# Local attention: softmax sums on VectorE, PSUM banks dealt out anew, two layernorm operations on PSUM operands

## The edit

The exponentials no longer write sums; VectorE adds up each row of 64 exponentials ahead of the reciprocal. The norms get bank 5 to themselves; V and `hidden` move to bank 3, which the second half of the values shares. TensorE's waits follow the banks: `project_v` and `hidden` now wait for the evacuation of the latest values, `values` waits for that of V and for `gated`. In the feed-forward layernorm `gains` falls away: the variance goes to other columns of bank 7, so the centred values stay in PSUM, and one operation multiplies them by gain and `rstd`, from PSUM into PSUM; the bias is then added from PSUM. The lists of stages stay as they were, but for `gains`.

```diff
-        B_NORM, B_SCORE, B_V, B_WO, B_FFN = 2, 4, 5, 6, 7
-        B_VALUES = B_NORM, B_NORM + 1
+        B_V, B_SCORE, B_NORM, B_WO, B_FFN = 3, 4, 5, 6, 7
+        B_VALUES = B_V - 1, B_V
...
             def project_v(n):
+                    if before["values"]:
+                        e.wait_ge(s_oev, before["values"])
...
             def norms(n):
-                if before["values"]:
-                    e.wait_ge(s_oev, before["values"])
-                before["norms"] += 1
+                if n:
+                    e.wait_ge(s_ln, n)
...
             def values(n):
-                e.wait_ge(s_ln, before["norms"])
-                if before["values"]:
-                    e.wait_ge(s_oev, before["values"])
+                if n:
+                    e.wait_ge(s_oev, n)
+                e.wait_ge(s_vev, before["project_v"])
+                if before["hidden"]:
+                    e.wait_ge(f_gu, 3 * before["hidden"])
...
             def variance(f):
-                e.wait_ge(f_xg, f + 1)
-                e.matmul(PS[:, B_FFN, 0:HALF], MEAN, c2[:, :], start=True, stop=True).then_inc(f_var, 1)
+                e.wait_ge(f_sq, f + 1)
+                e.matmul(PS[:, B_FFN, HALF:2 * HALF], MEAN, c2[:, :], start=True, stop=True).then_inc(f_var, 1)
...
             def hidden(f):
                 e.wait_ge(s_vev, before["project_v"])
+                if before["values"]:
+                    e.wait_ge(s_oev, before["values"])
...
             def exps(n, h):
                     x = e.activation(pe_[:, p, u * DH:(u + 1) * DH], PS[:, B_SCORE, u * DH:(u + 1) * DH],
-                                     ACT.Exp, bias=nb[:, p, u:u + 1], scale=rq[:, n % 4, u:u + 1],
-                                     accum_out=sm[:, p, u:u + 1])
+                                     ACT.Exp, bias=nb[:, p, u:u + 1], scale=rq[:, n % 4, u:u + 1])
...
             def deviation(f):
-                e.activation(rstd[:, :], PS[:, B_FFN, 0:HALF], ACT.Ln, bias=KC[:, 2:3]).then_inc(f_ln, 1)
+                e.activation(rstd[:, :], PS[:, B_FFN, HALF:2 * HALF], ACT.Ln, bias=KC[:, 2:3]).then_inc(f_ln, 1)
...
             def sums(n):
+                e.tensor_reduce(sm[:, p, 0:4], pe_[:, p, 0:4 * DH].rearrange("p (u k) -> p u k", u=4),
+                                AX.X, ALU.add).then_inc(s_sm, 1)
+                e.wait_ge(s_sm, n + 1)
                 e.reciprocal(rs[:, p, 0:4], sm[:, p, 0:4]).then_inc(s_rs, 1)
...
-            def gains(f):
-                l = f // 2
-                e.wait_ge(f_sq, f + 1)
-                e.tensor_scalar(xg[:, :], PS[:, B_FFN, 0:HALF], CO[:, l * NV + C_G:l * NV + C_G + 1], None,
-                                ALU.mult).then_inc(f_xg, 1)
-
             def normed(f):
-                e.tensor_tensor(xg[:, :], xg[:, :], rstd[:, :], ALU.mult).then_inc(f_n, 1)
+                scaled = PS[:, B_FFN, HALF:2 * HALF]
+                e.scalar_tensor_tensor(out=scaled, in0=PS[:, B_FFN, 0:HALF],
+                                       scalar=CO[:, l * NV + C_G:l * NV + C_G + 1], in1=rstd[:, :],
+                                       op0=ALU.mult, op1=ALU.mult).then_inc(f_n, 1)
                 e.wait_ge(f_n, f + 1)
-                e.tensor_scalar(hl[:, :], xg[:, :], CO[:, l * NV + C_B:l * NV + C_B + 1], None,
+                e.tensor_scalar(hl[:, :], scaled, CO[:, l * NV + C_B:l * NV + C_B + 1], None,
                                 ALU.add).then_inc(f_h, 1)
```

More of the change, by code:

```diff
@@ L113, in build @@
         rstd = sb("rstd", [P, HALF])
-        xg = sb("xg", [P, HALF])
         hl = sb("hl", [P, HALF])
@@ L198, in build @@
         s_mx = sem("s_mx")
+        s_sm = sem("s_sm")
         s_nb = sem("s_nb")
@@ L217, in build @@
         f_sq = sem("f_sq")
-        f_xg = sem("f_xg")
         f_var = sem("f_var")
@@ L434, in rounds @@
                         stage(n)
-        B_NORM, B_SCORE, B_V, B_WO, B_FFN = 2, 4, 5, 6, 7
-        B_VALUES = B_NORM, B_NORM + 1
+        B_V, B_SCORE, B_NORM, B_WO, B_FFN = 3, 4, 5, 6, 7
+        B_VALUES = B_V - 1, B_V
         def local_pe(e):
-            before = dict(values=0, norms=0, project_v=0, hidden=0)
+            before = dict(values=0, project_v=0, hidden=0)
             def project(n):
@@ L899, in local_dve @@
                 (quantize, 7, 1), (quantize, 7, 2), (middle, 1, -1), (rotary, 4, 2), (turn, 4, 0),
-                (quantize, 7, 3), (sums, 4, 1), (gains, 1, -1), (quantize, 7, 4), (keys, 4, 2),
+                (quantize, 7, 3), (sums, 4, 1), (quantize, 7, 4), (keys, 4, 2),
                 (partners, 4, 3), (normed, 1, -1), (maxima, 4, 2), (quantize, 7, 5), (rotary, 4, 3),
```

## What the kernel has to compute

```python
def attn_layer(x, Wqkv, qs, ksc, Wo):
    q, k, v = split(x @ Wqkv)
    q, k = l2norm(q) * qs, l2norm(k) * ksc
    q = q * cos * scale + rotate_half(q) * sin * scale      # k with 1 / scale
    sim = where(mask, -max, einsum('bhwie,bhwje->bhwij', bq, bk2) * 8.0)
    attn = softmax(sim, -1)                                  # 64 keys: own window and the one before
    return einsum('bhwij,bhwje->bhwie', attn, bv2) @ Wo

def ffn_layer(x, g, bln, W1, b1, W2, b2):
    xn = (x - mu) / sqrt(var + 1e-05) * g + bln
    a, gate = split(xn @ W1 + b1)
    return a * gelu(gate) @ W2 + b2

for i in range(6):
    x = attn_layer(shift_tokens(x), ...) + x
    x = ffn_layer(shift_tokens(x), ...) + x
```

## The kernel as it stood

| what | us |
|---|---|
| median of 3 runs (lowest, highest) | 450.56 (449.01, 452.37) |
| the profiled execution: its time, and the span of its slowest core | 448.45, 446.2 |
| busy in the span: TensorE, VectorE, ScalarE, GpSimd | 387.9, 315.4, 309.2, 218.7 |
| busy between 215 and 250 us: TensorE, VectorE, ScalarE, GpSimd | 33.34, 24.50, 29.32, 25.16 |
| between 120 and 330 us: TensorE waits for `hl` before `gate` (L576), total over 9 waits | 9.0 |
| between 120 and 330 us: TensorE waits for `sq` before `norms` (L493), total over 8 waits | 1.6 |

### Its profile

One profiled execution on the slowest core, in us unless ns is written; L12 is line 12 of the kernel. 1 busy time (PEld: TensorE's weight loads), 2 busy tenths in 40 slices (PEclk: granted clock), 3 DMA queues, 4 the chain that ended last, 5 costly groups with the idle time before them and its releaser, 6 DMA issues.

```text
span 446.2 us, 18442 instructions; the slowest of 8 cores (439.5 to 446.2 us)
## 1 busy us (share of the span) xinstructions
PE 387.9 (87%) x7636; PEld 311.6 (70%) x7636; DVE 315.4 (71%) x851; ACT 309.2 (69%) x927; POOL 218.7 (49%) x241
## 2 busy tenths in 40 slices
PE   7869887799998989898989898989899887598786
PEld 6647566577776877777877787777777776465675
DVE  2679987567573776767676767676867685998396
ACT  2559842678885887878787878888888773465350
POOL 1063352677572839494848475755555100566010
PEclk9989999999996999999999999999999999999999
DMA  6992006000034000600051005100000000000000
GB/s 158 316 327 82 1 1 189 3 5 3 3 99 142 4 1 5 225 16 4 3 199 46 1 4 192 51 3 3 4 4 3 2 2 0 2 1 0 3 1 13
DMA packets 10479, 23.72 MB, mean 53 GB/s; under 512 B 1086, under 2 KB 8476, under 8 KB 9628
## 3 DMA queue, kind: packets, MB, share of 16 engines
q1 hardware_dynamic: 10396, 22.54, 16.0%
HBM read 22.40 MB, written 0.13 MB: 50 GB/s over the span
## 4 chain that ended last, share of the span: by engine, by line
PE 56%; DVE 20%; ACT 11%; issue 7%; SPq 2%; DMA 2%; POOL 1%; DVEq 0%; ACTq 0%; POOLq 0%
PE PS L461 10%; PE PS L481 5%; PE PS L551 5%; PE PS L493 4%; PE PS L538 4%; PE PS L514 3%; PE PS L1042 3%; PE PS L1031 3%; PE PS L498 3%; PE PS L576 2%; PE PS L1015 2%; DVE xg L846 2%; DMA MSK<-in_mask 2%; DVE rt L769 2%; ACT sq L647 2%
## 5 line engine op out<-in xcount | busy, mean ns | idle before, releaser
L681 ACT ACTIVATE SH<-PS,nb,rq 128x64 f32<-128x64 f32 x192 | 75.1, 396 | 17.8 <-DVE nb L805 17.6
L937 POOL TENSOR_TENSOR qk<-t,rt 128x512 f32<-128x512 f32 x48 | 61.1, 1273 | 34.4 <-DVE t L779 32.6
L928 POOL TENSOR_TENSOR rt<-rt,LT 128x512 f32<-128x512 f32 x48 | 61.3, 1277 | 25.4 <-DVE rt L769 25.1
L461 PE MATMUL PS<-XS,WL 128*128 128x128 f32 x384 | 55.8, 290 | 3.5 <-issue 2.0
L945 POOL TENSOR_TENSOR SH<-SH,rs 128x256 f32<-128x256 f32 x48 | 29.3, 611 | 55.8 <-DVE rs L814 55.6
L461 PEld LDWEIGHTS PS<-XS,WL 128*128 128x128 f32 x384 | 48.0, 196 | 10.3 <-issue 7.8
L790 DVE TENSOR_SCALAR rq<-rn 128x4 f32<-128x4 f32 x48 | 11.7, 244 | 38.8 <-ACT rn L669 38.8
L681 ACT ACTIVATION_READ_ACCUMULATOR SH<-PS,nb,rq 128x1 f32 x192 | 37.3, 194 | 0.0
L493 PE MATMUL PS<-sq,MAT 128*128 128x256 f32 x96 | 31.0, 405 | 7.0 <-ACT sq L647 6.4
L910 POOL TENSOR_SCALAR LT<-TAB,CO 128x256 f32<-128x256 f32 x24 | 26.6, 1112 | 20.1 <-DMA MSK<-in_mask 20.1
L647 ACT ACTIVATE sq<-PS 128x512 f32<-128x512 f32 x48 | 28.6, 596 | 10.8 <-DVE rt L769 10.2
(11 more groups left out here) (193 smaller groups left out, 920.0 us busy)
## 6 DMA issues: line engine op xcount, KB each, us to landing
WL<-in_wl SPq DMA_DIRECT2D x6, 2048.0 KB, 9.4
WB<-in_w SPq DMA_DIRECT2D x8, 512.0 KB, 8.1
W<-in_f SPq DMA_DIRECT2D x6, 341.0 KB
WM<-in_wmod SPq DMA_DIRECT2D x2, 384.0 KB, 7.7
W<-in_f SPq DMA_DIRECT2D x6, 128.0 KB
TAB<-in_tabs SPq DMA_DIRECT2D x1, 512.0 KB, 7.9
WG<-in_wgu SPq DMA_DIRECT2D x2, 128.0 KB, 5.8
W<-in_f SPq DMA_DIRECT2D x6, 42.5 KB
```

The source lines that it names most:

```text
L461: m = e.matmul(PS[:, n % 2, i * HALF:(i + 1) * HALF], WL[:, l % 2, w:w + P], x, start=True, stop=True)
L681: x = e.activation(pe_[:, p, u * DH:(u + 1) * DH], PS[:, B_SCORE, u * DH:(u + 1) * DH], ACT.Exp, bias=nb[:, p, u:u + 1], scale=rq[:, n % 4 ...
L928: e.tensor_tensor(x, x, table, ALU.mult).then_inc(s_t2, 1)
L937: e.tensor_tensor(qk[:, p, :], t1[:, p, :], rt[:, p, :], ALU.add).then_inc(s_add, 1)
```

## On the chip

Slower: a run takes 2.0% more time than it did.

The changed kernel takes 458.48 us, median of 4 runs (456.55 to 459.61), against 449.78 us for the kernel before on the same chip: a ratio of 1.0196, 95% interval 1.0124 to 1.0268. It is slower, by about 8.7 us.

A forecast was written before the change was run, and what follows sets the result against it. The prediction took TensorE, working its list in order, to bound the local stage. From 450.6 us it took 2.4 for the layernorm and added 3 for the sums: 451.2 us, predicted as 451, range 446 to 457.

The forecast's parts named there:

- The bound: Local stage: TensorE works its list in order and idles little, mostly once a round, 0.94 us before `gate`.
- The layernorm and `hidden`: Feed-forward part: bias operation 1.17 to about 0.3 us, `gate` 0.85 us sooner, mostly lost at `hidden`; 0.2 us a round gained.
- The step that failed: Sum over the local stage's rounds: 450.6 - 2.4 + 3 = 451.2 us, no change within 1%, chance 0.52.
- The sums on VectorE: 48 reductions of about 0.43 us ahead of the partner exchange; TensorE waits 0.25 us a round, 3 us in all.
- The way to the other side: Delayed sums also hold up GpSimd's division and rotation; both exchanges lose 0.43 us a round, about 458 us; slower: chance 0.27.

## Afterwards

### Why the prediction was wrong

The main cause of the slowdown is the new use of the PSUM banks. With the old banks put back and everything else of the change kept, the kernel took 449.6 us (ratio 0.9992, 0.9949 to 1.0035) instead of 458.5; with the new banks alone in the kernel before it took 457.8 us. Two waits of TensorE make it up: `hidden`, the feed-forward stage behind `gate`, waits for the evacuation of the values, and the values wait for the evacuation of V. Distances below are between the starts of two stages on TensorE; two numbers are for the two kinds of round that alternate, the first for rounds whose values start with 32 matmuls, the second for those with 40.

- **The bound.** Said: TensorE, working its list in order, is the bound of the local stage. This held: the changed distances between its stages add up to 7.5 us of the 8.7 lost.
- **The layernorm and `hidden`.** Said: the bias operation falls to about 0.3 us, `gate` starts 0.85 us sooner, and most of it is lost as `hidden` waits for the evacuated values, which leaves 0.2 us a round. This was right and sized well. The operation fell from 1.17 to 0.35 us (in the other kind of round the multiplication ahead of it from 1.34 to 0.36; the forecast gave no row for its 0.3 us, but the runs bear it out), `gate` came 0.75 and 0.90 us sooner, and `hidden` 0.74 and 0.67 us later behind it: 0.12 us a round left. That the evacuation of the values would not move was right too: in eleven rounds it began 1.90 to 2.03 us behind the scores in both kernels. With the layernorm alone, on the old banks, the kernel took 444.3 us beside 449.0. With `hidden` alone moved to unused columns of another bank, the changed kernel fell from 458.5 to 451.0 us, and its loss beside the kernel before from 8.7 to 1.8 us. So this one wait took back about 7 us.
- **The step that failed: a term left out of the sum.** Gain and loss were summed as 2.4 us against 3 us and nothing else. The other half of the shared bank was not in it: the values now stand behind the evacuation of V, which ScalarE reaches only after the norms of the next item and a pair of exponentials. The distance from the projection's start to that of the values grew from 1.09 to 1.58 us in every round, 12 x 0.49 = 5.9 us. With this term the forecast would have been 451.2 + 5.9 = 457.1 us, close to the 458.5 measured. With the new banks alone in the kernel before, this wait is the only new one (1.94 instead of 1.09 us), and the kernel took 457.8 us beside 449.2. The timeline of the kernel before showed that a wait had to arise: there the evacuation of V ended at 194.21 us (193.62 plus 0.59), 0.33 us after the values had started at 193.88.

```profile
193.62 0.59 ACT L657 ACTIVATE lv<-PS 128x512 f32<-128x512 f32 x1
...
193.88 0.67 PE L538 MATMUL PS<-lpt,lv 32*64 32x64 f32 x32
```

Perfetto Trace Analysis in the Trainium skill, section Matmuls, asks that independent matmul groups rotate through different PSUM banks, so that the evacuation of one overlaps the next group's matmuls; the trace agrees, by these 0.49 us.

- **The sums on VectorE.** Said: they hold up the exchange and cost 0.25 us a round, 3 us. The norms of the third of a round's four items did come 0.30 and 0.20 us later in the changed kernel, so the size came out, but by luck: the wait for V hid the other half. With the old banks put back, the norms of the second item came late as well, and the two together by 0.55 and 0.44 us, 5.9 us over 12 rounds. Alone in the kernel before the sums cost 6.7 us (455.7 us): the second item's norms came 0.46 and 0.23 us later, the third's 0.26 and 0.19. With the new banks they cost next to nothing: put back to ScalarE in the changed kernel they left 458.9 us. There the values waited until 1.94 us after the projection's start, and with the sums on VectorE until 1.58: a shorter queue on ScalarE gave back 0.36 us a round. So the two terms depend on each other: with the sums and the new layernorm kept and `hidden` moved out of the way, the kernel took 451.0 us with the wait for V and, on the old banks, 449.6 us without it.
- **The way to the other side.** The forecast named 458 us for it, which is the time that came, by another way: both exchanges losing 0.43 us with nothing gained at `hidden`. Nothing to speak of was gained at `hidden`, but in the changed kernel only one norm a round came later, by 0.30 or 0.20 us; the rest of the loss was the wait for V. That the times agree is luck.

Timed apart, each beside the kernel before, the three parts come to about -4.8 us for the layernorm on PSUM operands, +6.7 us for the sums and +8.7 us for the banks. They don't add up to the +8.7 us of all three, because the banks swallow the layernorm's gain and hide the sums' loss.

### What to carry to other kernels

When tensors change PSUM banks, list for every pair that comes to share one which engine has to empty it, and where in that engine's order the emptying stands; the next tenant waits for the whole queue ahead of that. A gain ahead of one stage is worth only what the next stage in line can use, so follow it to the next wait before it is counted. Parts of a change should be timed apart: here one part gained 4.8 us by itself, and nothing of it was left in the whole.

### What the runs showed of the hardware

ScalarE's accumulator reads are shown as 37.3 us busy (192 of 194 ns), but they lie in part inside the exponentials' spacing: in the kernel before a pair and its two reads took 0.78 us until the next operation, and after the change a pair without them 0.60 us. Before and after:

```profile
186.73 0.40 ACT L681 ACTIVATE SH<-PS,nb,rq 128x64 f32<-128x64 f32 x1
...
187.51 0.47 ACT L664 ACTIVATE rl<-PS,KC 128x260 f32<-128x260 f32 x1
```

```profile
186.84 0.70 ACT L684 ACTIVATE SH<-PS,nb,rq 128x64 f32<-128x64 f32 x2
187.44 0.48 ACT L667 ACTIVATE rl<-PS,KC 128x260 f32<-128x260 f32 x1
```

That is 0.18 us a pair, by estimate 96 x 0.18 = 17 us in all, about half of what the busy time of the reads says.

The layernorm's two VectorE operations from SBUF to SBUF ended only behind GpSimd's operation when they began while it ran. In the kernel before the bias operation (L848) took 1.17 us in one round, until 183.52, beside a GpSimd operation that ended at 183.44, and 0.29 us in the next, where GpSimd's had just ended; there the multiplication (L846) took 1.34 us instead of 0.29:

```profile
182.03 0.29 DVE L846 TENSOR_TENSOR xg<-xg,rstd 128x128 f32<-128x128 f32 x1
182.07 1.37 POOL L928 TENSOR_TENSOR rt<-rt,LT 128x512 f32<-128x512 f32 x1 [1.08 <-DVE rt L769]
182.35 1.17 DVE L848 TENSOR_SCALAR hl<-xg,CO 128x128 f32<-128x128 f32 x1
...
204.72 1.27 POOL L928 TENSOR_TENSOR rt<-rt,LT 128x512 f32<-128x512 f32 x1 [1.09 <-DVE rt L769]
...
204.80 1.34 DVE L846 TENSOR_TENSOR xg<-xg,rstd 128x128 f32<-128x128 f32 x1 [0.16 <-ACT rstd L713]
...
206.17 0.29 DVE L848 TENSOR_SCALAR hl<-xg,CO 128x128 f32<-128x128 f32 x1
```

After the change, where both operations read PSUM, they took 0.36 and 0.35 us although GpSimd was busy from 182.47 to 183.74:

```profile
182.47 1.27 POOL L929 TENSOR_TENSOR rt<-rt,LT 128x512 f32<-128x512 f32 x1 [1.45 <-DVE rt L771]
```

The Trainium skill says in GPSIMD Engine Reference, 1. Specifications, that GpSimd shares its SBUF interfaces with VectorE, with contention for VectorE instructions that run in a 2-port mode or have two SBUF inputs. The trace agrees for the multiplication, which has two SBUF inputs: 1.34 us when it began beside GpSimd's operation, 0.29 us when it began ahead of it. Whether the bias operation, with one such input, ran in a 2-port mode, no run shows.
